# A convolution, attention and mixture-of-experts kernel: first loads on two queues, routing behind the maxima, and GpSimd for five normalised rows

**Profiler page.** One profiled execution on the slowest core, in us unless ns is written; L12 is line 12 of the kernel. 1 busy time (PEld: TensorE's weight loads), 2 busy tenths in 40 slices (PEclk: granted clock), 3 DMA queues, 4 the chain that ended last, 5 costly groups with the idle time before them and its releaser, 6 DMA issues.

```text
span 894.3 us, 19816 instructions
## 1 busy us (share of the span) xinstructions
PE 868.4 (97%) x6705; PEld 677.4 (76%) x6706; DVE 527.5 (59%) x1537; ACT 447.6 (50%) x1061; POOL 366.1 (41%) x457
## 2 busy tenths in 40 slices
PE   7999999999999999999999999999999999999996
PEld 5566777566777666777766677789999999999995
DVE  4676767787767787776878786755642222222221
ACT  3625367634358553338572536945444444444441
POOL 3240003161222133331313222454777665666765
PEclk9999999999999999999999999999999999999998
DMA  4100000300000210000142005596544443343331
GB/s 130 49 1 1 1 2 25 119 1 2 1 1 1 81 64 1 1 2 2 37 154 95 1 1 70 197 339 172 76 79 76 73 66 60 62 65 62 58 54 12
DMA packets 49774, 51.27 MB, mean 57 GB/s; under 512 B 12832, under 2 KB 42912, under 8 KB 49696
## 3 DMA queue, kind: packets, MB, share of 16 engines
q0 software_dynamic: 16768, 19.01, 13.0%
q1 hardware_dynamic: 30608, 31.11, 11.5%
q10 hardware_dynamic: 2320, 0.14, 0.2%
HBM read 33.13 MB, written 19.06 MB: 58 GB/s over the span
## 4 chain that ended last, share of the span: by engine, by line
PE 82%; DVE 9%; issue 3%; DMA 2%; POOL 2%; ACT 1%; ACTq 0%; POOLq 0%; SPq 0%; DVEq 0%
PE PS L1223 14%; PE PS L1234 14%; PE PS L733 13%; PE PS L1115 8%; PE PS L770 7%; PE PS L849 4%; PE PS L843 4%; PE PS L921 3%; PE PS L942 3%; PE PS L1040 2%; PE PS L838 2%; DVE neg_max L1494 2%; PE PS L926 2%; DMA out_dram<-low,row_of 2%; PE PS L937 1%
## 5 line engine op out<-in xcount | busy, mean ns | idle before, releaser
L2134 DVE TENSOR_SCALAR low<-PS,slot_gate 128x256 f32<-128x256 f32 x79 | 38.2, 484 | 196.8 <-DMA out_dram<-low,row_of 104.7
L1223 PE MATMUL PS<-low 128*128 128x128 f32 x1264 | 154.1, 275 | 0.0
L1494 DVE TENSOR_REDUCE neg_max<-PS 128x1 f32<-128x1024 f32 (+1 forms) x96 | 117.3, 1222 | 58.3 <-PE PS L849 21.6
L1234 PE MATMUL PS<-arena,low 128*128 x632 | 149.4, 380 | 0.2 <-issue 0.2
L1223 PEld LDWEIGHTS PS<-low 128*128 128x128 f32 x1264 | 147.5, 192 | 0.1
L733 PE MATMUL PS<-ident,arena 128*128 128x128 f32 x1008 | 132.3, 275 | 7.1 <-ACT arena L1353 4.6
L1353 ACT COPY arena<-PS 128x1024 f32<-128x1024 f32 x96 | 98.2, 1022 | 79.0 <-PE PS L733 79.0
L733 PEld LDWEIGHTS PS<-ident,arena 128*128 128x128 f32 x1008 | 114.7, 143 | 27.8 <-issue 17.8
L1234 PEld LDWEIGHTS PS<-arena,low 128*128 128x128 f32 x632 | 114.1, 191 | 12.6 <-issue 0.4
L1433 ACT ACTIVATE low<-PS 128x512 f32<-128x512 f32 x79 | 47.2, 597 | 147.0 <-PE PS L1223 147.0
L1340 ACT ACTIVATE arena<-PS,neg_max 128x1024 f32<-128x1024 f32 x64 | 71.6, 1119 | 66.4 <-DVE neg_max L1494 66.1
(11 more groups left out here) (279 smaller groups left out, 1359.8 us busy)
## 6 DMA issues: line engine op xcount, KB each, us to landing
arena<-in_L_ffn_W_dram SPq DMA_DIRECT2D x32, 512.0 KB, 8.9
out_dram<-t SPq DMA_DIRECT2D x4, 1024.0 KB, 8.7
arena<-in_x_dram SPq DMA_DIRECT2D x3, 1024.0 KB, 6.4
rows_scratch<-arena SPq DMA_DIRECT2D x4, 512.0 KB, 3.6
rows_scratch<-arena SPq DMA_DIRECT2D x8, 256.0 KB, 2.6
xg<-rows_scratch,token_of POOLq DMA_INDIRECT x79, 2.9
out_dram<-low,row_of POOLq DMA_INDIRECT x79, 3.8
arena<-in_x_dram SPq DMA_DIRECT2D x2, 512.0 KB, 4.6
```

The costliest lines, as they stand in the source:

```text
L1223: mm = pe.matmul(PS[:, 2 + p, hc * P:(hc + 1) * P], w1_now[:, p, c * H + hc * P:c * H + (hc + 1) * P], xgT[:, p, c, :], start=c == 0, stop ...
L1234: mm = pe.matmul(PS[:, 6 + p, 0:D], hT[:, p, c, :], w2_sb[:, bass.ds(e * (HC * D) + c * D, D)], start=c == 0, stop=c == HC - 1)
L1494: dve.tensor_reduce(dst, src, AX.X, ALU.max, negate=True).then_inc(s_max, 1)
```

**Timings so far.**

| | before |
|---|---|
| median of 3 runs | 896.77 us (895.48 to 897.61) |
| the profiled execution | 896.08 us, of which the span of the profile is 894.3 us |
| mean granted clock of TensorE | 0.997 of full speed |
| busy: TensorE matmuls | 868.4 us (97%) |
| busy: VectorE | 527.5 us (59%) |
| busy: ScalarE | 447.6 us (50%) |
| busy: GpSimd | 366.1 us (41%) |
| chain that ended last | TensorE 82%, VectorE 9%, no visible wait 3%, DMA 2%, GpSimd 2% |

**Task.**

```python
# layer 0, per sample: 1024 tokens
theta, phi, g = xf @ W_theta + b_theta, xf @ W_phi + b_phi, xf @ W_g + b_g
x = x + softmax(theta @ phi.T) @ g @ W_out + b_out
# layer 1: Nystrom attention on normalised rows
t = t + nystrom(layernorm(t)) @ w_out.T + b_out
# layer 2: top-2 mixture of experts on normalised rows
t = t + sum(gate[e] * (gelu(layernorm(t) @ W1[e]) @ W2[e]) for e in top2)
```

**Change tried.** The four small biases of the first projections are loaded by SyncE's queue, behind the two halves of the input, and no longer by ScalarE's queue between its weights. The filler before the first projection is cut from five rounds to one, and the first turn of the raw attention weights is put ahead of the first scores. The filler at the end of the convolution's loop is gone. In the loop, `route` runs one slot later and stands behind the maximum of that slot; its last step comes behind the last normalisation. The copy of the first keys moves ahead of that normalisation. GpSimd writes the first five normalised rows of every pass.

```diff
+    ON_POOL = range(5)
@@ GpSimd, for t in range(NT + 1)
                         deviation(t, i).then_inc(dev_ready, 1)
+                    if t in ON_POOL:
+                        if t == 0 and i >= 1:
+                            pool.wait_ge(xn2_stored, i * (16 * 3))
+                        pool.wait_ge(dev_ready, i * NT + t + 1)
+                        pool.tensor_scalar(xn[:, t, :], x1[:, t, :], aggr[:, t, 0:1], aggr[:, t, 3:4], ALU.subtract, ALU.mult).then_inc(xn_ready, 1)
@@ SyncE, behind the two loads of x
+            for k, b in enumerate((b_theta, b_theta, b_g, b_phi)):
+                sp.dma_start(bias_col[F * k:F * k + F, :], b.rearrange("(f o) -> f o", o=1)).then_inc(tpg_loaded, 16)
@@ TensorE
-            awake(7, 5)
+            awake(7, 1)
@@
+            pe.wait_ge(raw_w_loaded, 32)
+            prepare(0)
             phi_in(0)
             for k in range(2):
                 scores(0, k)
-            pe.wait_ge(raw_w_loaded, 32)
-            for n in range(2):
-                prepare(n)
+            prepare(1)
@@
-                    if s == NT:
-                        awake(5, 2)
@@ ScalarE
-            c = lambda ap: ap.rearrange("(f o) -> f o", o=1)
-            for k, (w, b) in enumerate(((w_theta, b_theta), (w_theta, b_theta), (w_g, b_g), (w_phi, b_phi))):
+            for k, w in enumerate((w_theta, w_theta, w_g, w_phi)):
                 act.dma_start(w_tpg[:, :, F * k:F * k + F], w.rearrange("(c p) f -> p c f", p=P)).then_inc(tpg_loaded, 16)
-                act.dma_start(bias_col[F * k:F * k + F, :], c(b)).then_inc(tpg_loaded, 16)
@@ VectorE
                     if s + 2 < NT:
                         maxima(s + 2)
+                    if 1 <= s < NT and i >= 1:
+                        route(s - 1)
@@
-                        if s >= 3:
+                        if s >= 3 and s - 3 not in ON_POOL:
+                            if s - 3 == len(ON_POOL):
+                                dve.wait_ge(xn_ready, i * NT + len(ON_POOL))
                             norm0(s - 3)
                     if s == NT - 1:
                         bulk(0, xT[:, 0, 0:512])
-                    if i >= 1:
-                        route(s)
@@
+                bulk(4, kT[:, 0, 0:512])
                 norm0(NT - 1)
-                bulk(4, kT[:, 0, 0:512])
+                if i >= 1:
+                    route(NT - 1)
                 run_sums(0)
```

**Estimate beforehand.** Two stretches were taken to decide, the start and the convolution's end, where VectorE is late: 1.5 + 3 x 0.9 + 0.6 = 4.8 us faster, so 892.0 us, with a range of 889.3 to 895.2 us.

**Outcome.** Slower: a run takes 1.3% more time than it did.

The changed kernel takes 907.94 us (four runs, 906.67 to 908.88), the kernel before beside it 896.54 us: a ratio of 1.0134 over the runs, with a 95% interval of 1.012 to 1.0147 (the medians alone give 1.0127). That is 11.4 us slower, where 4.8 us faster was forecast. The profiled execution took 908.01 us, with a span of 906.3 us.

A forecast was written before the change was run, and what follows sets the result against it.

The forecast's parts named there:

- The moved routing step: Passes 1 to 3, between last normalisation and landmark sums: priced at 0.72 us and about half a microsecond of scan.
- The start: First projection begins at 8.5 us, 3 us sooner; 1.5 us counted, as GpSimd's bias add can come later.
- The convolution's end: VectorE late in passes 1 to 3: up to 1.6 us free, moved routing against it; 0.9 us kept in each.
- GpSimd's room: GpSimd in the convolution's loop: less than 2.5 us of work in a slot of about 3.1 us.
- Pass 0: Convolution's end in pass 0, without routing: dropping the filler's 1.04 us is worth about 0.6 us.
- The other side: Gate weights over 2 us later, loop held 0.5 us, sums delayed 0.7 us in three passes: 899.4 us; slower 0.07.

**Why the prediction was wrong.**

The forecast was 892.0 us, 4.8 us faster; the kernel took 907.94 us, 11.4 us slower.

**The moved routing step: the step that failed.** The prediction saw that the last routing step would stand between the last normalised row and the landmark sums, and priced it at 0.72 us and about half a microsecond of scan. It took that price from a place where GpSimd was nearly idle: its bias row ended 0.1 us after the scan began, and nothing followed for 1.90 us. At the new place, the same normalised row releases both the routing step and, on GpSimd, a last bias row of 0.73 us and the 4.5 us bias add for the next sample. So the scan starts 0.03 us behind the bias add and lasts 4.76 us, where it lasted 0.42 us. TensorE runs dry, and its next projection runs at half clock (3.47 us for 1.98 us; the granted clock there is 0.50). Passes 1 and 2 are 13.1 us longer together; pass 3, without a bias add, has a scan of 0.42 us.

This is the main cause, shown from both sides: the bias add made to wait for the scan brings the changed kernel to 894.42 us, and the moved step with the moved copy of the keys, put alone into the kernel before, makes it 912.24 us where the kernel before takes 896.06 us. With filler on TensorE through the wait, the scans stay long and the clock stays full: up to the landmark means the clock is then 1.45 and 1.73 us of the 5.9 and 6.2 us that passes 1 and 2 lose, about a quarter, and the wait the rest.

Without the collision 1.6 us of the forecast 4.8 us are left, not clear of noise: 894.42 us beside 896.06 us (a ratio of 0.9978, 0.9956 to 1.0001). With filler at the start as well it is 3.1 us: 893.96 us beside 897.05 us (0.997, 0.9956 to 0.9983).

The Trainium skill, SBUF — State Buffer, section Who interferes with whom, says that a VectorE instruction with two SBUF inputs contends with a GpSimd instruction that reads SBUF; in the Trainium skill, SBUF — State Buffer, Summary: rules for kernel authors, the second of such a pair to issue "fully blocks until the first finishes". The traces agree for the scan: 4.76 us beside a bias add of 4.50 us, 0.42 us without one. Not every such pair shows it here: the sum of the one-hot rows just ahead of the scan, also with two inputs in SBUF, keeps its 0.73 us although a bias row of 0.73 us starts beside it.

**The start, 1.5 us.** The projection was put at 8.5 us and came at 7.94 us; that the bias add would eat part of the lead was right too. What was left out is the clock: TensorE, early, waits 2.69 us for the bias add and comes back at half clock, so the changed kernel reaches the landmark means of pass 0 0.3 us later than before. With the collision removed, ten runs went from 890.53 to 898.87 us: the four shortest, up to 892.16 us, had a mean granted clock of 0.997 or 0.998, the five longest, from 895.16 us, 0.993 or 0.994. Filler in that wait narrowed the spread to 3.4 us and, in its profile, brought the landmark means of pass 0 to 56.80 us (before 59.08 us). In two profiles the clock stayed at 1.00 with no filler there, and the means came at 55.35 us (the changed kernel with filler only in the wait for the scan) and 54.81 us (all normalised rows on VectorE): 3.7 and 4.3 us sooner than before, what pass 0 gains included. So the 1.5 us and more were there to be had, but the change as written got them in some executions only.

**The convolution's end, 0.9 us in each of passes 1 to 3.** It was not there even without the collision: with the bias add behind the scan, passes 1 and 2 take 142.5 and 142.5 us, before 142.6 and 142.3 us, and pass 3 gains 0.2 us from its first maximum to its landmark means (40.4 us, before 40.6 us). The prices given, up to 1.6 us free and 1.2 us for the moved step, leave 0.4 us and not 0.9. VectorE's copy of the turned rows, which was to come sooner, starts at 189.69 us there (before 189.75 us). The normalisations that left VectorE take 1.24 us each on GpSimd, and beside them VectorE's work on SBUF grows: the copies of the routing's picks and logits take 0.39 and 0.37 us beside a normalisation, where they took 0.17 and 0.22 us, and the one-hot rows 0.76 us beside the bias row behind it, where they took 0.42 us. What was gained on the last rows (the last normalised row starts at 195.34 us, before at 195.78 us) and by the earlier copy of the keys went to the moved routing step: the landmark sums start at 197.28 us, before at 197.11 us.

**GpSimd's room.** The prediction gave GpSimd less than 2.5 us of work in a slot of 3.1 us. A normalised row costs it 1.24 us, the sum is 2.76 us without gaps (0.23 + 0.57 + 1.24 + 0.72), and the rows follow each other every 3.1 us with hardly any room left. But this did not make the loss: with all normalised rows back on VectorE the kernel took 906.89 us.

**Pass 0**, with its filler gone, was priced at 0.6 us. From the third turn of probabilities to the landmark means it takes 29.56 us in the kernel with the bias add behind the scan and filler at the start, before 30.60 us: 1.0 us.

**The other side.** The strongest way to a slower time was given as 899.4 us, with the gate weights landing over 2 us later and the moved step costing 0.7 us in each of three passes. It named the right place at a ninth of its price; the bias add, which waits for the gate weights, came 0.8 us later.

**What to carry to other kernels.**

When an instruction is moved, look at what the other engines do at the new place and not only at its length in the old one; two things released by the same event start together. Long GpSimd operations on SBUF are better put where VectorE reads PSUM or makes the landmark sums: beside the bias add two copies from PSUM took 1.28 us and two such sums 1.28 us, as without it (1.27 and 1.28 us). One operand in SBUF is not enough to be safe: the last normalised row takes 0.81 us beside a bias row, where others take 0.38 us. A wait that orders the two engines can be worth more than the overlap. Work that arrives early and then has to wait can cost TensorE its clock, and with it the lead.

**What the runs showed of the hardware.**

A VectorE instruction held up by GpSimd shows as busy, not as idle: the scan's row has 4.76 us and no releaser, so that VectorE's busy time rose by 5.9 us while it had less to do. A duration that is longer in one pass than in another is the sign to look for.

A short wait can be enough to lose the clock. In the kernel with the bias add behind the scan, TensorE was idle for 1.88 us before its turn at 26.38 us and came back at 0.50; in the kernel with all rows on VectorE, where the bias add came sooner, it was idle for 0.79 us at this place and its clock stayed at 1.00, and in the changed kernel with filler in the wait for the scan it was idle for 1.59 us and the clock stayed too. The Trainium skill, TensorE: Matmul & The Clock Gate, Part 1, puts it so: "the default state is throttled, and activity releases the throttle." The traces agree: the clock is 0.50 behind the idle 1.88 us, and at 1.00 again from 34 us on, after TensorE had worked on at half clock.

When the gate weights land differs between executions: the bias add that waits for them starts at 16.93, 17.71, 17.83, 18.32 and 18.64 us in the five profiles with the new start.
